# Two-layer attention and expert network: order of the last layer's transposes and down groups, of unit 1's low-rank rows, and the last output tile on its own

## The diff under test

1. Last layer, TensorE: for batches 2 and 3 the transposes stand behind the sixth gate group (before: behind the fifth group and the down group after it). Two down groups follow them, and none follows the first gate group of the new batch. Batch 1's transposes keep their place.
2. Last layer, VectorE: the addition of a finished batch (`finish`) stands behind the split of the next batch's rows, in group 4 instead of group 3.
3. The last batch's second output tile is accumulated in `tb[0]` instead of in a half of `yb[0]`; the two tiles are added and stored one by one.
4. Unit 1, VectorE: the low part of the low-rank rows is made in step 0, ahead of that step's code operations, instead of in step 1 behind them.

```diff
-            for b in range(B):
+            for b in range(B - 1):
                 sp.wait_ge(x4_ok, b + 1)
                 sp.dma_start(t["out"][b].rearrange("(i p) d -> p i d", p=P), x[:, 2 * b:2 * b + 2, :])\
                     .then_inc(out_done, 16)
-            sp.wait_ge(out_done, 16 * B)
+            for i in range(2):
+                sp.wait_ge(x4_ok, B + i)
+                sp.dma_start(t["out"][B - 1, i * P:(i + 1) * P, :], x[:, 2 * B - 2 + i, :]).then_inc(out_done, 16)
+            sp.wait_ge(out_done, 16 * B + 16)
...
                         at = DOWN0 + f * D
-                        mm = pe.matmul(down_banks[b % 2][:, i * D:(i + 1) * D], h[0:K, n % GRING, i * P:(i + 1) * P],
-                                       w[0:K, at:at + D], start=(f == 0 and i == 0 and j == 0),
+                        apart = b == B - 1 and i == 1
+                        out = tb[0][:, 0:D] if apart else down_banks[b % 2][:, i * D:(i + 1) * D]
+                        mm = pe.matmul(out, h[0:K, n % GRING, i * P:(i + 1) * P],
+                                       w[0:K, at:at + D], start=(f == 0 and j == 0 and (i == 0 or apart)),
                                        stop=(f == NG - 1 and j == 2), skip_group_check=True)
+                    if b == B - 1 and f == NG - 1 and i == 0:
+                        mm.then_inc(last_tile_mm, 1)
                 mm.then_inc(down_mm, 1)
...
             for n in range(B * NG + GLAG):
                 if n < B * NG:
                     gate_up(n // NG, n % NG)
-                if n >= GLAG:
+                if n == 2 * NG - 1 or n == 3 * NG - 1:
+                    transpose_x3(n // NG + 1)
                     down((n - GLAG) // NG, (n - GLAG) % NG)
-                if n % NG == 4 and n // NG + 1 < B:
-                    transpose_x3(n // NG + 1)
+                    down((n - GLAG + 1) // NG, (n - GLAG + 1) % NG)
+                elif n >= GLAG and n != 2 * NG and n != 3 * NG:
+                    down((n - GLAG) // NG, (n - GLAG) % NG)
+                if n == NG - 2:
+                    transpose_x3(1)
...
             def unit(u, turn, shared=False, after_shared=False, width=0, extra=None):
                 for s in range(STEPS):
-                    if s == 1 and u:
+                    if s == 1 and u and not after_shared:
                         low_rows(u, UTOK if shared else SLOTS)
...
                     if s == 8 and u <= E:
                         up_rows(u + 1, 1 - turn)
+                    if s == 0 and after_shared:
+                        low_rows(u, SLOTS)
                     if extra is not None:
                         extra(s)
...
                 if f == 4 and b + 1 < B:
                     x3T_split(b + 1)
+                if f == 4 and b > 0:
+                    finish(b - 1)
...
-                if f == 3 and b > 0:
-                    finish(b - 1)
-            finish(B - 1)
+            last = 2 * B - 2
+            dve.wait_ge(last_tile_mm, 1)
+            dve.tensor_tensor(x[:, last, :], x[:, last, :], down_banks[(B - 1) % 2][:, 0:D], ALU.add).then_inc(x4_ok, 1)
+            dve.wait_ge(down_mm, B * NG)
+            dve.tensor_tensor(x[:, last + 1, :], x[:, last + 1, :], tb[0][:, 0:D], ALU.add).then_inc(x4_ok, 1)
```

More of the change, by code:

```diff
@@ L307, in program @@
         down_mm = sem("down_mm")
+        last_tile_mm = sem("last_tile_mm")
         x4_ok = sem("x4_ok")
```

## The program it belongs to

```python
x = x + xattn0(layernorm(x), ctx)           # x: 4 batches x 256 tokens x 256
x = x + moe(layernorm(x))                   # below
x = x + softmax(mask(scores(ctx) * layernorm(x)))
x = x + lut_ffn(layernorm(x))               # below

def moe(x):   # 8 experts, top 2, 320 slots each, hidden 1024, rank 32; and a shared one
    for each expert e: y = gelu(b @ w1 + b1) @ w2 + b2 + gelu(b @ wd) @ wu
    out = sum(prob * y[slot]);  return out + 0.2 * shared(x)

def lut_ffn(x):   # gate, up: 688 x 256, down: 256 x 688, each weight lut[idx], 16 entries
    return (silu(x @ gate.T) * (x @ up.T)) @ down.T
```

## Baseline

| | |
|---|---|
| median of 3 runs (range) | 305.8 us (305.75 to 312.18) |
| the profiled execution: its time, its span | 306.0 us, 304.2 us |
| busy TensorE, VectorE, ScalarE, GpSimd | 290.8, 240.4, 155.3, 116.5 us |
| granted TensorE clock | 1.00 |
| chain that ended last | TensorE 74%, VectorE 12%, ScalarE 7% |
| last layer's first gate matmul | starts at 245.69 us |

### Profiler output for the unedited kernel

How to read it: one execution, slowest core, us unless ns; L and a number is a source line. 1 busy time by engine, 2 the same in 40 slices (tenths; PEclk the granted TensorE clock), 3 DMA queues, 4 the chain that set the end, 5 groups by cost and what they waited for, 6 DMA issues and landing times.

```text
span 304.2 us, 5858 instructions
## 1 busy us (share of the span) xinstructions
PE 290.8 (96%) x1911; PEld 253.1 (83%) x1911; DVE 240.4 (79%) x638; ACT 155.3 (51%) x369; POOL 116.5 (38%) x143
## 2 busy tenths in 40 slices
PE   7988998998999999999999999999999999989895
PEld 5545686977888998989989898999888899979795
DVE  4888878638989888889888898898985768796632
ACT  2677986225554755546556465555533633535210
POOL 7427410150518165280743806042061224443431
PEclk9999999999999999999999999999999999999999
DMA  7933207540958539195482935647044000010101
GB/s 214 328 139 95 80 0 230 171 138 5 296 163 221 172 79 349 52 253 174 101 286 61 291 134 131 209 78 226 1 43 140 0 1 2 0 37 0 37 0 69
DMA packets 21841, 38.06 MB, mean 125 GB/s; under 512 B 3131, under 2 KB 12411, under 8 KB 21820
## 3 DMA queue, kind: packets, MB, share of 16 engines
q1 hardware_dynamic: 17340, 32.55, 32.5%
q0 software_dynamic: 4480, 5.25, 9.2%
HBM read 31.37 MB, written 6.42 MB: 124 GB/s over the span
## 4 chain that ended last, share of the span: by engine, by line
PE 74%; DVE 12%; ACT 7%; issue 2%; POOL 2%; DMA 1%; SPq 0%; DVEq 0%; ACTq 0%
PE yb L799 27%; PE hb L780 27%; PE yb L814 6%; PE hb L925 4%; PE tb L692 4%; PE yb L940 1%; POOL rstd L454 1%; PE rb L940 1%; DVE xn L1195 1%; PE yb L925 1%; DMA projw<-projw_dram 1%; ACT sm L982 1%; DVE bst L1189 1%; DVE h L1667 1%; DVE x L1338 1%
## 5 line engine op out<-in xcount | busy, mean ns | idle before, releaser
L799 PE MATMUL yb<-raw,h 128*128 128x256 f32 x384 | 96.3, 380 | 0.1
L1095 ACT ACTIVATE h<-hb,b 128x320 f32<-128x320 f32 (+1 forms) x80 | 44.5, 558 | 63.7 <-PE hb L780 59.0
L799 PEld LDWEIGHTS yb<-raw,h 128*128 128x128 f32 x384 | 69.0, 189 | 7.4 <-ACT h L1095 0.5
L780 PE MATMUL hb<-xT_hi,w_hi 128*128 128x320 f32 (+1 forms) x180 | 71.4, 397 | 0.5 <-ACT small L1099 0.5
L780 PE MATMUL hb<-xT_lo,w_hi 128*128 128x320 f32 (+1 forms) x180 | 58.7, 326 | 0.0
L780 PE MATMUL hb<-xT_hi,w_lo 128*128 128x320 f32 (+1 forms) x180 | 58.6, 325 | 0.0
L554 POOL DMA_INDIRECT xacc_dram<-ysb,row_of x16 | 28.5, 1778 | 77.8 <-ACT ysb L962 75.4
L1221 DVE COPY_PREDICATED pick<-bits,pick 128x544 int32<-128x544 uint8 x56 | 43.3, 774 | 0.6
L538 POOL DMA_INDIRECT xg<-xnorm_dram,row_of x24 | 28.7, 1197 | 34.4 <-DVE row_of L1479 17.8
L1580 DVE TENSOR_TENSOR w_lo<-raw,w_hi 128x256 fp32r<-128x256 f32 x84 | 34.7, 415 | 7.4 <-ACT w_hi L962 7.3
L780 PEld LDWEIGHTS hb<-xT_hi,w_hi 128*128 128x128 f32 x180 | 33.9, 188 | 5.1 <-issue 2.2
(11 more groups left out here) (226 smaller groups left out, 512.5 us busy)
## 6 DMA issues: line engine op xcount, KB each, us to landing
raw<-w1pack_dram SPq DMA_DIRECT2D x30, 384.0 KB, 4.9
raw<-w2pack_dram SPq DMA_DIRECT2D x30, 384.0 KB
idx<-idx_dram SPq DMA_DIRECT2D x8, 272.0 KB
x<-x_dram SPq DMA_DIRECT2D x4, 256.0 KB, 4.7
xnorm_dram<-xn SPq DMA_DIRECT2D x2, 512.0 KB, 5.8
xacc_dram<-x SPq DMA_DIRECT2D x2, 512.0 KB, 8.4
x<-xacc_dram SPq DMA_DIRECT2D x4, 256.0 KB, 3.9
out_dram<-x SPq DMA_DIRECT2D x4, 256.0 KB, 2.1
```

What stands on the lines that cost most here:

```text
L780: mm = pe.matmul(hb[s % RING][:, 0:n], w[:, s, k * P:(k + 1) * P], a[:, turn, k, 0:n], start=(i == 0), stop=(i == len(terms) - 1))
L799: mm = pe.matmul(yb[c // 2][:, (c % 2) * D:(c % 2 + 1) * D], h, w, start=(s == 0 and c % 2 == 0), stop=(s == STEPS - 1), skip_group_check= ...
L1095: act.activation(hidden(s - 1, shared, turn), bank[:, 0:n], ACT.Gelu, bias=b1[:, expert, s - 1:s])\
```

## A guess before measuring

The prediction took TensorE to set the time almost everywhere, busy 290.8 us, 96% of the span. Closed idle time of 1.35 + 1.0 + 0.4 = 2.75 us gave 303.1 us, range 302.1 to 304.4.

## Measured

The kernel now needs 0.77% less time.

| | before | after |
|---|---|---|
| median | 305.76 us | 303.54 us |
| ratio, 95% interval | | 0.9923 (0.9911 to 0.9935) |
| profiled execution: time, span | 306.0, 304.2 us | 303.54, 301.6 us |

The kernel is faster by 0.77%. That is 2.35 us of 305.76, and the interval reaches from 2.0 to 2.7 us; the medians differ by 2.2 us and the two spans by 2.6 us.

The account below looks back on a forecast made before the run.

Parts of the forecast that it names:

- the term of the end: Behind the last matmul: last addition of 0.69 us becomes one of half the elements, last store half as long; about 0.4 us.
- Unit 1's low-rank rows: Unit 1: rows made ahead of step 0's code operations remove TensorE's wait; 1.35 us, carried to the end.
- Turn to the last batch: Last layer: transposes still begin at 283.26, next batch near 285.45 instead of 285.88, a down group already done; net 1.0 us.
- The same turn one batch earlier: Last layer, one turn before the last: brings nothing more, its lead of 1.1 us is waited out at the last turn.
- The strongest way to the other side: Moved additions delay attention by 0.7 us per turn and last gate products; unit 1's 1.35 us meets a weight wait; 306.3 us.

## Review

### Why the prediction was right, and where it was off

**Main cause, and the sum.** The time fell from 305.76 to 303.54 us, by 0.77% (0.65 to 0.89%), because two stretches of idle TensorE time were closed that nothing later waits out: a wait of 1.35 us in unit 1, and about 1 us at the turn to the last batch. 303.1 us had been forecast, with a range of 302.1 to 304.4 us: the sum of 2.75 us was 0.4 us larger than the 2.35 us (2.0 to 2.7) of the ratio. Of this 0.3 us is the term of the end, which was mis-sized; the rest is less than the measurement tells apart. In the two traces the gains are 1.45 us up to the first of the two changed turns, 1.06 us from there to the last matmul and 0.08 us behind it, 2.6 us in all.

**Unit 1's low-rank rows: forecast 1.35 us, right.** TensorE stood 1.35 us for rows that VectorE made behind code operations which nobody waited for. With the rows first, the matmul that needs them starts at 71.97 instead of 73.40 us. With this edit alone the kernel was 1.3 us faster (ratio 0.9958, 0.9944 to 0.9972), and TensorE's waits in the last layer stayed at 1.8 and 1.1 us. So the lead is carried over the 200 us in between, as forecast: the units are bound by TensorE, and the last layer's VectorE chain starts when TensorE gets there.

**Turn to the last batch: forecast 1.0 us, right.** The transposes were expected to stay where VectorE's normed rows put them, and the next batch's gate to start some 0.4 us earlier with a down group of 0.71 us already done, less 0.1 us for the moved addition. Measured in the two traces, the lead at the transposes went from 1.45 to 1.38 us, since the addition does delay the attention; at the first gate matmul it was 1.71 us, and at the last matmul 2.51 us. That is 2.51 - 1.45 = 1.06 us. With the changed order of the last layer alone, the last addition ended 0.98 us earlier, and the two runs of that kernel were 0.8 us faster, without an interval. With the additions alone put back ahead of the splits, the gate started 2.62 us behind the transposes instead of 2.29 us: that part is worth 0.33 us, and TensorE's order 0.71 us.

**The same turn one batch earlier: forecast nothing, right.** TensorE loses 0.83 us for the normed rows and 0.54 us for the split there before the change; after it 0.14 us of the first is left and the second is gone. With this turn alone put back, both waits return and the kernel still takes 303.43 us, for the wait at the last turn shrinks from 1.10 to 0.24 us. The normed rows of the last batch come from a chain of VectorE, ScalarE and GpSimd that holds no matmul, and so a lead of TensorE ends there.

**The end: forecast 0.4 us, and this term was mis-sized.** The step said that the last addition becomes one of half the elements and the last store one of half the length. Both did: the last addition ends 0.74 us behind the start of the last matmul, where it was 1.00 us, and the output has landed 2.60 us behind it instead of 3.16. What the step left out is that the program ends only when GpSimd has closed its stream too. Its closing DRAIN takes 4.78 us in every trace, from 0.04 us ahead of its last product on. Before, it was done 0.1 us ahead of SyncE's, and the store set the end; with the output landing 0.56 us sooner, GpSimd sets it. From the start of the last matmul to the end of the span it is 3.49 us instead of 3.57, so the term is 0.09 us. With one tile, one addition and one store again, and all else changed, it was 3.57 us again, and the ratio 0.9924 against 0.9923. A store of 256 KB lands 2.1 us after its issue and one of 128 KB 1.8 us. The Trainium skill, "DMA: Bandwidth & Descriptors", section "Anatomy of one DMA — SWDGE (gpsimd) path", says that about 2 us of a transfer do not depend on its size; those are transfers that GpSimd describes and these are SyncE's, but the trace shows the same shape, 0.3 us less for half the bytes.

**What stays open.** That GpSimd's closing DRAIN sets the end is read from seven traces; no run moved GpSimd's last product to see the end move with it, and why the DRAIN takes 4.78 us no run shows. And the spans differ by 2.6 us where the ratio gives 2.35 us (2.0 to 2.7): a profile is one execution, and single executions of one kernel differ by some tenths.

**The strongest way to the other side** was that moved additions delay the attention and that unit 1's lead runs into a wait for weights, to 306.3 us. The delay exists, but it is 0.07 us from turn to turn (14.85 us between the transposes instead of 14.78), not 0.7 us. A wait for weights did not appear: from unit 1 to the last turn the view of the waits lists none for TensorE in the kernel after.

### What to carry to other kernels

Price an idle stretch by what ends it *and* by the next point where the waiting engine meets a chain of the other engines: time won ahead of such a point is waited out there, as the 1.10 us wait for the normed rows shows, while the same move at the last such point is kept whole. Where an engine serves a waited-for operation and unhurried background work in turn, a change of order of a few lines is worth the full wait (here 1.3 us), so look in the timeline for what stands ahead of the releasing instruction. Before shortening the last step, look at everything that the end waits for, the closing instructions of idle engines too: here the output landed 0.56 us sooner, and the kernel ended 0.09 us sooner, because another engine's last step was next in line. Moving that engine's last work forward would be the next thing to try.

### What the hardware showed beyond what was expected

- GpSimd's closing DRAIN took 4.78 us in all seven traces, 4.0 us of it behind the end of its last product, and set the end of the three kernels whose last output landed early enough. In the kernel after, the closing DRAIN of SyncE took 0.01 us.
- Halving the last store brought the landing from 2.1 to 1.8 us behind its issue only.
- Two ScalarE functions of different tables in turn cost one load of 1.28 us and no drain beside it: 273.56 to 274.87 us between two activations.
- The first matmul behind a wait holds TensorE longer: 0.19 us to the next matmul's start at 285.88 us before, against 0.12 us at 284.17 us after, where there was no wait. A closed wait gave this 0.07 us back in addition. It isn't the wait alone: the first matmul behind the transposes, for which no wait is shown, took 0.20 us too (282.29 to 282.49 after).
